# Index columns copied one chunk ahead in the gathers and scatters of a four-layer graph network

## Chip, cores and metric

One core of a Trainium2 chip. The metric is the device time of one execution in microseconds, as the median of several runs.

## What is computed

Four graph layers run one after the other on 100,000 nodes with 64 features and 50,000 edges. Each layer normalizes x over its features, clamps it at zero, computes messages over the edges and adds the result to x:

- layer 0: one-head attention (leaky ReLU, softmax over the edges of a target node), then tanh
- layer 1: four-head attention with edge features, batch normalization over all nodes, GELU
- layer 2: attention with queries, keys and values that get linear terms of the edge features
- layer 3: two rounds of messages through one of three matrices per edge type, summed by target node into a GRU cell, then normalization over all nodes

```
h = relu(layernorm(x)); x = x + L0(h, src, dst)
h = relu(layernorm(x)); x = x + L1(h, src, dst, edge_attr_16)
h = relu(layernorm(x)); x = x + L2(h, src, dst, edge_attr_18)
h = relu(layernorm(x)); x = x + L3(h, src, dst, edge_type, edge_weight)
```

The edges come sorted by target, so a segment sum is a running sum along the edge list, and only the last edge of each target writes its row.

## The kernel before

The edges are sorted and turned into lists of row numbers ahead of the layers (`prep_lists`); each list lies in the core's memory as 128 partitions by 392 columns, one column for 128 edges. The layers work on chunks of 512 edges (`CE`), that is four columns (`TPC`), so there are 98 chunks (`c.NCH`). The edge stages are named after their scopes: l0 (`conv_gat`), l1 (`conv_gatv2`), l2 (`conv_rpe`), l3a and l3b (`conv_rgcn`, the two rounds of layer 3).

In every edge stage GpSimd (POOL) runs `gather_scatter`. Its loop, written by `slots`, has one slot per chunk: gather chunk i (`Rows.gather`, L847) and scatter the chunk that lags behind by 6 (l0, l3b) or 7 (l1, l2) (`Scatter.scatter`, L874). l3a gathers only. At the head there are slots with a gather alone, at the end slots with a scatter alone. `slots` writes some turns out and puts the others into a hardware loop of four slots, in which chunk numbers are register values.

A gather has these steps, all on POOL's one queue: wait until the rows' buffer of the ring of four is free (`rows_free`, raised by the engine that has read chunk i-4); copy the chunk's four index columns into a small buffer `num` of another ring of four (L851); wait for the copy (L852); issue four indirect DMAs of 128 rows each (L855). In l2 there are two lists, so two copies and eight DMAs. A scatter waits until the DMAs that read its index buffer four chunks ago have ended, copies the columns into `snum` (L877), waits for the copy (L878) and for the result (`out_ready`, L879), and issues four indirect DMAs (L881).

A wait is written by `hold` (L195): a wait on a semaphore and a nop (L198) behind it, so that the wait stands in an instruction of its own.

The compute engines take a gathered chunk through two or three more slots: VectorE normalizes (h), TensorE transposes and multiplies, ScalarE does exponentials and copies, VectorE does the running maximum and sums as scans. VectorE waits for the gather's DMAs (`Rows.wait`); the engine that writes a result buffer waits until its scatter of four chunks ago has landed (`Scatter.free`). SyncE (SP) loads masks and stores fill rows through its own DMA queue.

Of the kernel before, what the change touches and what calls it, by code (L numbers as in the profile page):

```python
# [33 lines left out]
TPC = 4  # L34
# [116 lines left out]
def following(c, k):  # L151

    if k is None or k.last:
        return None
    if isinstance(k.t, int):
        return Chunk(k.t + k.u, 1 - k.u, c.NCH)
    return Chunk(k.t + k.u, 1 - k.u, c.NCH, k.r + (1 if k.q == 3 else 0), (k.q + 1) % 4)
# [7 lines left out]
def slots(eng, total, lags, body, step=None):  # L165

    turns = total // 2
    head = 1 + -(-lags // 2)  # L170
    head += (turns - 1 - head) % 2

    def turn(t, pair=None):
        for u in range(2):
            if step:
                step.restart(u, pair is None and t == 0)
            ks = []
            for lag in range(lags + 1):
                uu, tt = (u - lag) % 2, t + (u - lag) // 2
                if pair is not None:  # L180
                    ks.append(Chunk(pair * 2 + tt, uu, total, pair + tt // 2, 2 * (tt % 2) + uu))
                else:
                    ks.append(Chunk(tt, uu, total) if 0 <= tt < turns else None)
            body(*ks)

    for t in range(head):
        turn(t)
    with eng.Fori(0, (turns - 1 - head) // 2) as pair:
        for i in range(2):
            turn(head + i, pair)  # L190
    for t in range(turns - 1, turns + -(-lags // 2)):
        turn(t)


def hold(eng, sem, n):  # L195

    eng.wait_ge(sem, n)
    eng.nop(nofuse=True)  # L198
# [636 lines left out]
class Rows:  # L835
# [8 lines left out]
        self.rows_free = s.sem("rows_free")  # L844
        self.per = 16 * TPC * len(lists)

    def gather(self, pool, k):  # L847
        if not k.round:
            hold(pool, self.rows_free, k.n - 4)
        for m, (_, _, _, lst) in enumerate(self.lists):  # L850
            pool.tensor_copy(self.num[k.q][:, m, :], lst[:, bass.ds(k.i * TPC, TPC)]).then_inc(self.num_ready, 1)  # L851
        hold(pool, self.num_ready, k.n * len(self.lists))  # L852
        for m, (table, w, at, _) in enumerate(self.lists):
            for j in range(TPC):
                pool.indirect_dma_start(self.buf[k.q][:, j, at:at + w], None, table,  # L855
                                        bass.IndirectOffsetOnAxis(ap=self.num[k.q][:, m, j:j + 1], axis=0)
                                        ).then_inc(self.gathered[k.q], 16)
# [5 lines left out]
class Scatter:  # L863
# [7 lines left out]
        self.snum_ready = s.sem("snum_ready")  # L871
        self.out_ready = s.sem("out_ready")

    def scatter(self, pool, k):  # L874
        if not k.round:
            hold(pool, self.scattered[k.q], 16 * TPC * k.r)
        pool.tensor_copy(self.num[k.q][:], self.lst[:, bass.ds(k.i * TPC, TPC)]).then_inc(self.snum_ready, 1)  # L877
        hold(pool, self.snum_ready, k.n)  # L878
        hold(pool, self.out_ready, k.n)  # L879
        for j in range(TPC):  # L880
            pool.indirect_dma_start(self.table, bass.IndirectOffsetOnAxis(ap=self.num[k.q][:, j:j + 1], axis=0),  # L881
                                    self.out[k.q][:, j, 0:self.cols], None, bounds_check=self.rows - 1, oob_is_err=False
                                    ).then_inc(self.scattered[k.q], 16)
# [18 lines left out]
def gather_scatter(pool, c, rows, sct, lag):  # L902

    def body(*ks):
        if ks[0]:
            rows.gather(pool, ks[0])
        if sct and ks[lag]:
            sct.scatter(pool, ks[lag])
    slots(pool, c.NCH, lag if sct else 0, body)
    if sct:  # L910
        sct.done(pool, c.NCH)
# [1214 lines left out]
```

## Time and profile before

| what | value |
|---|---|
| median of 3 runs | 8312.51 us (8312.29 to 8321.82) |
| the profiled execution | 8383.41 us, its span 8381.7 us |
| mean granted TensorE clock | 0.66 of full speed |
| busy share of the span | POOL 65%, VectorE (DVE) 62%, TensorE (PE) 48%, ScalarE (ACT) 29% |
| stage l0 | 867 to 2200 us of the span |
| stage l1 | 2210 to 3510 |
| stage l2 | 4205 to 5990 |
| stage l3a | 5998 to 6790 |
| stage l3b | 6813 to 8012 |

The rest of the span is preparation (up to 867 us), work on whole node tables between l1 and l2, and the last pass over the nodes. Busy shares leave out waits, semaphore and register instructions and the issuing of DMAs by other queues; an indirect DMA on POOL counts as busy while POOL writes its descriptors, not while rows move. "Idle before" is the time in which an engine did nothing ahead of an instruction, with what ended it; "issue" means that the profile shows no one. An engine's sequencer, which reads instructions and waits on semaphores ahead of the engine itself, is shown with a q (POOLq).

### The profile page before, as it was taken

What the parts mean: (1) busy time and instruction counts of PE and PEld (TensorE: products, weight loads), DVE (VectorE), ACT (ScalarE), POOL (GpSimd) and SP (SyncE); (2) the same over time, 40 slices, a digit from 0 to 9 for tenths busy, and PEclk for the clock granted to TensorE, in tenths of its full rate; (3) what the DMA queues carried; (4) which work ended last, traced back from release to release, by engine and by line L of the source; (5) the groups of instructions that cost most, each with busy time, mean ns of one, the idle gap of its engine ahead of it and who ended that gap; (6) DMA issues with size and microseconds to landing.
All of it is one profiled execution on the core that took longest, in us unless ns stands there. A gap on an engine that the chain in (4) does not pass through costs nothing. (4 is left out here: it accounts for less than half of the span.)

```text
span 8381.7 us, 70561 instructions
## 1 busy us (share of the span) xinstructions
PE 3982.8 (48%) x11974; PEld 2131.2 (25%) x11974; DVE 5215.8 (62%) x9194; ACT 2429.3 (29%) x5053; POOL 5419.2 (65%) x5757
## 2 busy tenths in 40 slices
PE   0000444444376666400046666666577766666610
PEld 0000111111133333200024444444343433333300
DVE  4338766666487777699246666666555556555544
ACT  0001333333344444333023333333222222222200
POOL 5760677777577777688767777777445546666643
PEclk9999655555576666655555555555688888777755
DMA  2222222222343443377211111111122222121256
GB/s 73 72 69 105 69 67 64 66 66 64 79 115 102 103 102 101 108 210 216 51 33 42 42 42 42 42 42 42 43 63 65 65 49 43 40 40 41 40 162 210
DMA packets 846543, 647.68 MB, mean 77 GB/s; under 512 B 656112, under 2 KB 684269, under 8 KB 846271
## 3 DMA queue, kind: packets, MB, share of 16 engines
q1 hardware_dynamic: 691399, 463.53, 19.3%
q0 software_dynamic: 150560, 157.85, 8.4%
q10 hardware_dynamic: 4512, 25.60, 0.9%
q14 instruction: 59, 0.48, 0.0%
q8 instruction: 13, 0.21, 0.0%
HBM read 385.69 MB, written 274.56 MB: 79 GB/s over the span
## 5 line engine op out<-in xcount | busy, mean ns | idle before, releaser
L855 POOL DMA_INDIRECT l_rows<-x,l_num x1176 | 1188.6, 1011 | 461.3 <-issue 394.8
L1543 POOL DMA_INDIRECT er_edge_rows<-eat,all_perm x392 | 539.2, 1376 | 144.8 <-issue 131.4
L881 POOL DMA_INDIRECT o<-l_out,l_snum x392 | 465.9, 1188 | 193.2 <-issue 184.0
L855 POOL DMA_INDIRECT l_rows<-in_x,l_num x392 | 460.9, 1176 | 181.0 <-issue 103.6
L881 POOL DMA_INDIRECT xh<-l_out,l_snum x392 | 393.2, 1003 | 236.8 <-issue 178.8
L881 POOL DMA_INDIRECT x<-l_out,l_snum x392 | 420.9, 1074 | 183.8 <-issue 92.2
L881 POOL DMA_INDIRECT g<-l3b_out,l3b_snum x392 | 400.1, 1021 | 182.0 <-issue 148.7
L855 POOL DMA_INDIRECT l3b_rows<-g_rows,l3b_num x392 | 391.9, 1000 | 182.9 <-issue 130.9
L1086 POOL DMA_INDIRECT pre_src_rows<-in_x,all_idx_src x392 | 390.9, 997 | 164.8 <-issue 131.5
L855 POOL DMA_INDIRECT l3a_rows<-xh,l3a_num x392 | 380.9, 972 | 170.6 <-issue 100.2
L1713 PE MATMUL l_p_ea<-all_ident,l_ea 128*32 128x128 f32 x392 | 99.0, 406 | 726.6 <-ACT l_ea L1628 706.5
L1272 PE MATMUL l_p_hT<-all_ident,l_h 128*128 128x128 f32 x392 | 109.3, 434 | 612.2 <-DVE l_h L671 612.2
L428 PE MATMUL prep_ptk<-all_ident,prep_key 128*128 128x128 f32 x72 | 20.1, 435 | 700.1 <-DVEq L375 351.0
L821 PE MATMUL l_p_sums<-all_ident,l_sums 128*128 128x128 f32 x1176 | 317.8, 424 | 50.5 <-DVE l_sums L783 33.1
L675 ACT ACTIVATE l_n_sq<-l_n_cen 128x512 f32<-128x512 f32 (+1 forms) x392 | 223.4, 570 | 396.0 <-DVE l_n_cen L662 233.4
L1731 PE MATMUL l_p_score<-l_vT,all_w_head 68*128 68x512 f32 x196 | 200.4, 1126 | 268.2 <-issue 142.7
L1990 PE MATMUL l3b_p_gate<-all_w_gate,l3b_acc 128*128 128x256 f32 x784 | 308.9, 563 | 18.6 <-DVEq L1941 11.0
L1740 PE MATMUL l_p_qkv<-all_w_rpe,l_eaT 19*128 19x128 f32 x784 | 310.5, 497 | 0.0
L1982 PE MATMUL l3b_p<-all_ident,l3b_hm 128*128 128x128 f32 x392 | 145.3, 383 | 339.4 <-DVEq L1934 265.7
L1739 PE MATMUL l_p_qkv<-all_w_qkv,l_hT 128*128 128x128 f32 x784 | 296.2, 482 | 5.7 <-issue 4.8
L303 ACT ACTIVATE prep_pay<-prep_pay 128x512 f32<-128x512 f32 x136 | 85.7, 630 | 713.8 <-DVEq L389 360.0
L1990 PE MATMUL l3a_p_gate<-l3a_w_gate,l3a_acc 128*128 128x256 f32 x784 | 262.5, 494 | 56.7 <-DVEq L1941 56.6
(383 smaller groups left out, 12681.5 us busy)
## 6 DMA issues: line engine op xcount, KB each, us to landing
l_far<-far_d SPq DMA_DIRECT2D x196, 256.0 KB
x<-ts_row SPq DMA_DIRECT2D x31, 812.5 KB
d_xrow<-x SPq DMA_DIRECT2D x31, 812.5 KB, 4.5
l_far<-far_s SPq DMA_DIRECT2D x98, 256.0 KB
o<-l_fill_o SPq DMA_DIRECT2D x97, 256.0 KB
g<-l_fill SPq DMA_DIRECT2D x97, 256.0 KB
xh<-l_fill_h SPq DMA_DIRECT2D x97, 256.0 KB
ts_xin<-in_x SPq DMA_DIRECT2D x31, 800.0 KB
```

The costliest lines, as they stand in the source:

```text
L675: act.activation(self.sq[:], self.cen[:], ACT.Square).then_inc(self.squared, 1)
L821: ins = pe.transpose(self.p_sums[:, j * P:(j + 1) * P], self.sums[k.u][:, j * P:(j + 1) * P], c.ident[:])
L855: pool.indirect_dma_start(self.buf[k.q][:, j, at:at + w], None, table, bass.IndirectOffsetOnAxis(ap=self.num[k.q][:, m, j:j + 1], axis=0)) ...
L881: pool.indirect_dma_start(self.table, bass.IndirectOffsetOnAxis(ap=self.num[k.q][:, j:j + 1], axis=0), self.out[k.q][:, j, 0:self.cols], N ...
L1086: pool.indirect_dma_start(c.src_rows[:, t, :], None, x, bass.IndirectOffsetOnAxis(ap=c.idx_src[:, t:t + 1], axis=0)).then_inc(c.src_gather ...
L1272: ins = pe.transpose(p_hT[:, j * P:(j + 1) * P], h[:, j, :], c.ident[:])
L1543: pool.indirect_dma_start(c.edge_rows[:, t, :], None, eat, bass.IndirectOffsetOnAxis(ap=c.perm[:, t:t + 1], axis=0)).then_inc(c.edges_gath ...
L1731: pe.matmul(p_score[:], c.w_head[:], vT[k1.u][:], start=True, stop=True).then_inc(m["scored"], 1)
L1739: pe.matmul(p_qkv[:, at], hT[:, at], c.w_qkv[:], start=True, stop=False)
L1740: ins = pe.matmul(p_qkv[:, at], eaT[0:19, at], c.w_rpe[:], start=False, stop=True)
L1982: pe.transpose(p_01[:, cols], hm[:, j, 0:P], c.ident[:])
L1990: ins = pe.matmul(p_gates[:, j, :], acc[k1.u][:, j * P:(j + 1) * P], w_gate[:], start=True, stop=True)
```

## The change

The index copies are taken out of their place between the wait for a free buffer and the present chunk's DMAs. A gather or scatter of chunk i now copies the columns of chunk i+1, in front of its own DMAs, and waits for the copy of chunk i, which was issued in the slot before. The first chunk of a stage copies its own columns as well; the last copies none. Because a copy now comes before the next chunk's wait for a free row buffer, the gather's copy has a wait of its own: for the DMAs that read this index buffer four chunks earlier (`gathered`).

```diff
-    def gather(self, pool, k):
+    def copy_num(self, pool, k):
+        if not k.round:
+            hold(pool, self.gathered[k.q], self.per * k.r)
+        for m, (_, _, _, lst) in enumerate(self.lists):
+            pool.tensor_copy(self.num[k.q][:, m, :], lst[:, bass.ds(k.i * TPC, TPC)]).then_inc(self.num_ready, 1)
+
+    def gather(self, pool, k, nxt):
         if not k.round:
             hold(pool, self.rows_free, k.n - 4)
-        for m, (_, _, _, lst) in enumerate(self.lists):
-            pool.tensor_copy(self.num[k.q][:, m, :], lst[:, bass.ds(k.i * TPC, TPC)]).then_inc(self.num_ready, 1)
+        if k.start:
+            self.copy_num(pool, k)
+        if nxt:
+            self.copy_num(pool, nxt)
         hold(pool, self.num_ready, k.n * len(self.lists))
...
-    def scatter(self, pool, k):
+    def copy_num(self, pool, k):
         if not k.round:
             hold(pool, self.scattered[k.q], 16 * TPC * k.r)
         pool.tensor_copy(self.num[k.q][:], self.lst[:, bass.ds(k.i * TPC, TPC)]).then_inc(self.snum_ready, 1)
+
+    def scatter(self, pool, k, nxt):
+        if k.start:
+            self.copy_num(pool, k)
+        if nxt:
+            self.copy_num(pool, nxt)
         hold(pool, self.snum_ready, k.n)
         hold(pool, self.out_ready, k.n)
...
-            rows.gather(pool, ks[0])
+            rows.gather(pool, ks[0], following(c, ks[0]))
         if sct and ks[lag]:
-            sct.scatter(pool, ks[lag])
+            sct.scatter(pool, ks[lag], following(c, ks[lag]))
```

## Rows read from the trace of the kernel before

**Rows 1.** Busy time by stage (l0, l1, l2, l3b): stretch, length, busy us of each engine, clock, DMA, GB/s

```profile
867.00:2200.00 1333.00, 590.55 (x1176) 216.90 (x1176) 917.41 (x1862) 506.80 (x1177) 966.25 (x981) 0.53 0.23 66
2210.00:3510.00 1300.00, 851.23 (x2555) 396.27 (x2553) 969.66 (x1681) 532.10 (x1086) 903.23 (x983) 0.66 0.41 105
...
4205.00:5990.00 1785.00, 1123.30 (x3332) 703.02 (x3332) 1148.08 (x2058) 577.14 (x1471) 1240.22 (x1471) 0.52 0.15 40
...
6813.00:8012.00 1199.00, 773.80 (x2752) 452.74 (x2752) 701.77 (x1480) 320.78 (x592) 832.10 (x980) 0.77 0.20 41
```

**Rows 2.** Waits of POOL, whole span: who waited for whom, us in total, times, longest

```profile
POOL l3a_num L851 <- DVEq L1935: 204.1, 86, 3.7
...
POOL l_rows L855 <- POOL l_num L851: 143.9, 175, 0.8
...
POOL x L881 <- POOL l_snum L877: 90.3, 94, 1.0
...
POOL l3b_rows L855 <- POOL l3b_num L851: 52.0, 62, 0.9
...
POOL l_num L851 <- ACT all_idx_pos L1369: 31.8, 4, 17.7
...
POOL g L881 <- POOL l3b_snum L877: 27.2, 29, 1.0
```

**Rows 3.** Timeline of l0, POOL and VectorE: start, us, instruction, idle before

```profile
1402.03 1.28 DVE L783 TENSOR_TENSOR_SCAN l_sums<-l_ex,l_sums 128x512 f32<-128x512 f32 x1
...
1402.39 1.68 POOL L855 DMA_INDIRECT l_rows<-in_x,l_num  x1 [0.30 <-issue]
...
1405.95 0.42 DVE L656 TENSOR_REDUCE l_n_mean<-l_rows 128x4 f32<-128x256 f32 x1 [2.33 <-DMA l_rows<-in_x,l_num]
```

**Rows 4.** Timeline of l2, VectorE's product of queries and keys, two chunks

```profile
5201.88 0.29 DVE L1674 TENSOR_TENSOR l_prod<-l_qk 128x128 f32<-128x128 f32 x1 [3.15 <-issue]
...
5219.21 0.29 DVE L1674 TENSOR_TENSOR l_prod<-l_qk 128x128 f32<-128x128 f32 x1 [2.51 <-issue]
```

**Rows 5.** Timeline of l1, POOL: end of a gather, then a scatter, then the next gather

```profile
3004.94 0.94 POOL L855 DMA_INDIRECT l_rows<-x,l_num  x1 [0.30 <-issue]
3005.88 0.20 POOL L877 COPY l_snum<-all_scat_d 128x4 int32 x1
3007.03 1.01 POOL L881 DMA_INDIRECT o<-l_out,l_snum  x1 [0.95 <-issue]
...
3011.69 0.97 POOL L881 DMA_INDIRECT o<-l_out,l_snum  x1 [0.31 <-issue]
3012.66 0.20 POOL L851 COPY l_num<-all_idx_src 128x4 int32 x1
3013.69 1.01 POOL L855 DMA_INDIRECT l_rows<-x,l_num  x1 [0.83 <-issue]
```

**Rows 6.** The same slot, POOL's sequencer: lines 881 and 198, ns, first and last start

```profile
L881 POOLq MOVE  x4: 29/29/29, 3006.2 to 3007.9; - x4
...
L198 POOLq EVENT_SEMAPHORE  x1: 17/17/17, 3012.9 to 3012.9; - x1
```

**Rows 7.** Timeline at the start of l1, POOL

```profile
2210.45 0.61 POOL L1103 COPY l_fill_h<-all_zero_rows 128x512 f32<-128x512 f32 x1
...
2211.21 1.02 POOL L1351 DMA_INDIRECT l_end_rows<-x,all_idx_end  x1 [0.15 <-issue]
```

**Rows 8.** Timeline, VectorE's first step per chunk: l1 (19 chunks apart), l3b (16 apart)

```profile
2269.70 0.69 DVE L1408 TENSOR_REDUCE l_n_mean<-l_rows 128x8 f32<-128x512 f32 x1
...
2474.34 0.69 DVE L1408 TENSOR_REDUCE l_n_mean<-l_rows 128x8 f32<-128x512 f32 x1
...
6848.35 0.17 DVE L1924 COPY l3b_w<-all_wrel 128x12 f32<-128x12 f32 x1 [0.24 <-DVE l3b_gru_a L1768]
...
7015.72 0.17 DVE L1924 COPY l3b_w<-all_wrel 128x12 f32 x1 [0.37 <-DVE l3b_gru_a L1768]
```

**Rows 9.** POOL's indirect DMAs of l0, grouped: count, busy us, mean ns, idle before

```profile
L855 POOL DMA_INDIRECT l_rows<-in_x,l_num x392 | 460.9, 1176 | 181.0 <-issue 103.6 <-POOL l_num L851 77.4
...
L881 POOL DMA_INDIRECT x<-l_out,l_snum x392 | 420.9, 1074 | 183.8 <-issue 92.2 <-POOL l_snum L877 90.3 <-DVE l_out L1253 1.0
```

## The prediction

> **What bounds the kernel now.** I read the busy time by stage first, then what GpSimd (POOL) waited for, then single slots of its timeline, then VectorE's pace. A slot is one turn of the loop: the gather of chunk i and the scatter of chunk i-6 or i-7. [Rows 1] give the four stages that both gather and scatter. Per chunk (98 of them) l0 takes 1333/98 = 13.6 us, l2 18.2 and l3b 12.2; l1 takes (1300 - 32)/98 = 12.9 without the 31.8 us in which POOL waited at its head for ScalarE [rows 2]. [Rows 2] also say who made POOL wait: other engines only in l3a (204.1 us, for VectorE to free the row buffers) and at that head of l1. Otherwise POOL waits for itself, each time the first indirect DMA of a group for the index copy just ahead of it: 0.82 us in l_rows (143.9/175), 0.96 in the x scatters (90.3/94), 0.84 and 0.94 in l3b. So in l0, l1 and l3b POOL never rests and nobody holds it: it is the bound. [Rows 3] show the other side of that: VectorE sits 2.33 us until the gather has landed.
>
> In l2 POOL is as full, but a second loop is as long. VectorE's product of queries and keys starts at 5201.88 and again at 5219.21 [rows 4], 17.33 us apart, each time after 2.5 to 3.2 us for which no DMA is named: by the code it waits there for ScalarE's copy of TensorE's product of that chunk, which itself needs VectorE's h. That ring holds no POOL work, so l2 is bound by compute, with POOL at its heels. l3a is bound by compute outright (those 204.1 us).
>
> **The change, part by part.** Arithmetic and number of copies and DMAs stay the same. Each stage's first slot holds two sets of copies, its last none.
>
> *The gap after the copy.* [Rows 5], one slot of l1: the DMA group ends at 3005.88, the copy starts at once (0.20 us), the scatter's first DMA starts 0.95 us after the copy; at 3012.66 the same for the gather, with 0.83 us. Between DMAs of a group lie 0.30 us. [Rows 6] show why: the instruction behind the wait ran at 3012.9, right after the copy's end (3012.86), and the DMA began 0.8 us later, at 3013.69. That is the sequencer preparing the DMA, paid in the open because it stood still until the copy was over. Where it doesn't stand still it is ahead: its four register moves for the scatter's four DMAs ran between 3006.2 and 3007.9, while the first was still running. After the change the semaphore was raised a slot earlier, the sequencer passes the wait while POOL works on the former group, and the DMA is queued when the copy ends. The nearest row of that state is [rows 7]: at the start of l1 a copy ends at 2211.06 and a DMA with no wait between them starts at 2211.21, 0.15 us. I take 0.15. The bounds are 0.30, the gap between queued DMAs [rows 5], and 0.83, the gap as it is.
>
> Savings per stage, where POOL is the bound: l0 98 x (0.82 - 0.15) + 98 x (0.96 - 0.15) = 66 + 79 = 145 us. l1: 0.68 and 0.80; its first 7 slots are set by compute (the 31.8 us above), so 91 x 0.68 + 98 x 0.80 = 140 us. l3b: 98 x 0.69 + 98 x 0.79 = 145 us.
>
> *Is compute fast enough to follow?* [Rows 8] have VectorE's pace where it was still catching up with POOL and thus free of it: l1 (2474.34 - 2269.70)/19 = 10.8 us per chunk, l3b (7015.72 - 6848.35)/16 = 10.5. POOL would need 12.9 - 1.5 = 11.4 in l1 and 12.2 - 1.5 = 10.7 in l3b. l1 follows; l3b only just, so I take 135 of its 145. In l0 POOL would need 12.1, and the 2.33 us wait per chunk shows room for the 1.5.
>
> *Contention.* VectorE stretches POOL's work: in [rows 3] a DMA lasts 1.68 us and ends 0.76 us after a scan of 1.28 us did. Over l0 gathers average 1.18 and scatters 1.07 us [rows 9] against 0.94 and 0.97 unstretched [rows 5]; 392 x 0.24 + 392 x 0.10 = 133 us of stretch. What hits an open gap today costs nothing; the gaps removed are 1.5 of 13.6 us, so some 133 x 0.11/0.89 = 16 us more would be hit. I charge 35 us for the three stages (bounds 0 and 70).
>
> *The wait for the older copy.* Before copying for chunk i+1 POOL now waits until the DMAs that read that index buffer, those of chunk i-3, have landed: one more wait and nop per gather (for scatters the wait exists today and moves one chunk forward). The last gather of [rows 3] ends at 1404.07 and VectorE starts on its rows at 1405.95, so landing takes 1.9 us, against three slots. The wait is met; its instructions run on the sequencer while the former group runs, so I cost it at nothing. Without that cover one more wait costs the 0.13 us by which the scatter's gap (two waits) exceeds the gather's [rows 5]. Queued behind it on POOL are all DMAs of the slot; SP's queue is not touched.
>
> *l2 and l3a:* nothing. POOL would reach its limit of four chunks ahead and wait there for compute.
>
> Sum: 145 + 140 + 135 - 35 = 385 us. The profiled execution took 8383.4 us (span 8381.7); the runs' median is 8312.5, 0.85% less. Scaling 385 by that changes it by 3 us, so I subtract it from the median: 8312.5 - 385 = 7927.5, about 7928.
>
> **The rivals.**
> *The gap stays (slower).* If the 0.8 us after a copy belong to the copy itself (a DMA is prepared only once the engine is empty), nothing is gained, and each gather pays 0.13 us for its new wait: 3 x 98 x 0.13 = 38 us, 8351. It decides if the mean gap comes out at 0.83 or more. For it: every gap behind an index copy is that long today. Against: [rows 6, 7]. Chance 0.06.
>
> *Contention takes it.* If one more scan per slot blocks a DMA as in [rows 3], where it cost 1.68 - 0.94 = 0.74 us, that is 3 x 98 x 0.74 = 218 us, so a gain of 167: 8146. For it: VectorE's work is started by POOL's landings, so the two keep a fixed phase and a hit repeats in every slot. Against: with POOL busy throughout, most scans hit something already. The Trainium skill, page "SBUF — State Buffer", section "Who interferes with whom", speaks against this change here: a VectorE instruction with two SBUF inputs and a GpSimd instruction that reads SBUF block each other for the whole instruction, whoever came second. The row agrees (the DMA ran on past the scan it overlapped); by that rule a blocked DMA could cost up to the scan's full 1.28 us. Chance 0.12.
>
> *Compute takes over.* If compute, without its slack, needs 11.5 us in l3b and 12.0 in l1, they give 98 x 0.7 = 69 and 98 x 0.9 = 88 instead of 135 and 140: gain 145 + 69 + 88 - 35 = 267, 8046. For it: l3b's margin is 0.2 us. Chance 0.12.
>
> *l2 gives too.* POOL's slot there is 1785/98 us with head and drain, and its ring 17.33; if POOL holds it back by some 0.3 us, 98 x 0.3 = 29 us more: 7898. Chance 0.08.
>
> *No effect:* the queue is not as deep as I read it and the sequencer meets each DMA late anyway: 8312. Chance 0.02.
>
> **How the numbers follow.** The forecast has what is left, 0.60. With gaps of 0.30 it loses 6 x 98 x 0.15 = 88 us (8016), with 70 us of contention another 35 (8051); with that and part of a compute limit it reaches 8100, my upper end. Downward, no added contention (35) and l2's 29 give 7864, and 0.05 us off each group's first DMA (1.01 against some 0.96 us) another 29: lower end 7835. Left out are the rivals at 8146, 8312 and 8351, together 0.20. A measurement of this kernel can tell about 0.2% (17 us) from no change. Faster: 0.60 + 0.12 + 0.12 + 0.08 = 0.92; same 0.02; slower 0.06.
>
> **What would show it.** Right: the first DMA of each group starts 0.15 to 0.30 us after the copy; POOL's slots fall to about 12.1, 11.4 and 10.8 us in l0, l1 and l3b; in l2 and l3a POOL waits more and the stage lasts as long. Wrong: gaps still near 0.8 us; copies or DMAs stretched by as much as the gap lost; POOL waiting for VectorE or ScalarE in l1 or l3b; or l2 changing by more than 30 us.

## The result and the profile after

The kernel with the change took 8437.97 us (median of 9 runs, 8386.92 to 8487.01), the kernel before, on the same chip, 8320.43 us (10 runs). The ratio over all these runs is 1.0114, 95% interval [1.0078, 1.015] (the two medians alone lie 1.4% apart): slower by 1.1%, where 4.6% faster was forecast.

The profiled execution of the changed kernel has a span of 8394.0 us, against 8381.7 before, only 12 us more. The table below resolves this: the one profiled execution of before happened to have a last pass over the nodes some 75 us longer than that of after. So stages are compared, not spans. Same view as [rows 1], of the kernel after, stages l0, l1, l2 and l3b:

```profile
871.00:2060.00 1189.00, 595.83 (x1176) 217.13 (x1176) 916.95 (x1861) 507.27 (x1177) 975.32 (x978) 0.53 0.26 73
2075.00:3400.00 1325.00, 844.22 (x2553) 384.96 (x2553) 976.93 (x1682) 530.04 (x1085) 876.46 (x978) 0.65 0.40 103
4102.00:5886.00 1784.00, 1123.21 (x3328) 703.50 (x3328) 1150.16 (x2058) 577.04 (x1469) 1273.43 (x1463) 0.52 0.15 40
6729.00:8098.00 1369.00, 817.37 (x2752) 456.12 (x2750) 702.03 (x1474) 314.20 (x589) 831.56 (x979) 0.72 0.18 36
```

l0 fell from 1333 to 1189 us, l1 rose from 1300 to 1325, l3b from 1199 to 1369. In l3b the busy times of VectorE (702.03 against 701.77) and POOL (831.56 against 832.10) hardly changed; TensorE's rose by 44 us (817.37 against 773.80), at a mean granted clock of 0.72 of full speed against 0.77. So most of the 170 us added there is waiting, and the question is who waits for what.

**The gap did fall.** Timeline of the kernel after, POOL in l0, the place that answers to [rows 3] and [rows 5]:

```profile
1403.27 0.64 POOL L887 COPY l_snum<-all_scat_d 128x4 int32 x1
1404.08 1.01 POOL L897 DMA_INDIRECT x<-l_out,l_snum  x1 [0.17 <-POOL l_snum L887]
...
1408.92 0.21 POOL L852 COPY l_num<-all_idx_dst 128x4 int32 x1
1409.29 1.93 POOL L864 DMA_INDIRECT l_rows<-in_x,l_num  x1 [0.16 <-POOL l_num L852]
...
1415.30 0.63 POOL L887 COPY l_snum<-all_scat_d 128x4 int32 x1
```

0.17 and 0.16 us, where [rows 5] have 0.95 and 0.83. The slot is 1415.30 - 1403.27 = 12.0 us; its mean over l0 is 12.15 (13.62 before).

**What POOL waits for now.** Waits of the kernel after, POOL, whole span; the rows answer to [rows 2] (L852, L864, L897 are the former L851, L855, L881):

```profile
POOL l3b_num L852 <- DVEq L1951: 260.7, 42, 8.6
POOL l3a_num L852 <- DVEq L1951: 227.3, 89, 8.9
POOL l_num L852 <- ACT all_idx_pos L1385: 160.8, 36, 9.0
...
POOL l_rows L864 <- POOL l_num L852: 52.1, 146, 0.7
...
POOL x L897 <- POOL l_snum L887: 15.7, 92, 0.2
```

The two last rows are what is left of the gap, 0.36 and 0.17 us each time, where [rows 2] have 0.82 and 0.96. The first and the third are new: in l3b POOL waits 260.7 us for VectorE to free the row buffers, and in l1 160.8 us for ScalarE, where [rows 2] had none for l3b and 31.8 us for l1. POOL has become the one that waits, yet VectorE and ScalarE are not busier.

**What the compute engines wait for.** Waits of the kernel after in l3b (6729 to 8098 us), VectorE and ScalarE:

```profile
DVE l3b_gates L1977 <- DMA l_far<-far_d: 333.3, 43, 15.3
ACT l3b_h L1906 <- remote: 258.9, 33, 16.4
```

The kernel before has neither row in l3b. The first names a load of the attention's masks, which l3b never loads; by the code L1977 waits for TensorE's product `l3b_p_gate`. So the name is a wrong inference, and what ended the wait has to be read off the timeline. Kernel after, all engines, a stretch of l3b:

```profile
7047.87 0.27 PE L1999 MATMUL l3b_p<-all_ident,l3b_pair 128*128 128x128 f32 x1
7047.98 0.21 POOL L852 COPY l3b_num<-all_idx_pos 128x4 int32 x1
7048.35 1.02 POOL L864 DMA_INDIRECT l3b_rows<-g_rows,l3b_num  x1 [0.16 <-issue]
...
7048.77 3.49 PE L2006 MATMUL l3b_p_gate<-all_w_gate,l3b_acc 128*128 128x256 f32 x8 [0.63 <-DVEq L1957]
...
7053.78 1.01 POOL L897 DMA_INDIRECT g<-l3b_out,l3b_snum  x1 [0.17 <-issue]
7055.09 0.99 POOL L897 DMA_INDIRECT g<-l3b_out,l3b_snum  x1 [0.30 <-issue]
7055.89 0.60 ACT L1906 ACTIVATE l3b_h<-l3b_p 128x512 f32<-128x512 f32 x1 [10.51 <-issue]
...
7057.67 0.97 POOL L897 DMA_INDIRECT g<-l3b_out,l3b_snum  x1 [0.30 <-issue]
...
7060.87 1.22 DVE L1977 TENSOR_TENSOR l3b_gates<-l3b_p_gate,l3b_b_gate 128x1024 f32<-128x1024 f32 x1 [9.54 <-DMA l_far<-far_d]
```

TensorE's last transpose ends at 7048.14; ScalarE, idle all the while, starts to read it at 7055.89, 7.75 us later. TensorE's gate product ends at 7052.26; VectorE, idle too, takes it up at 7060.87, 8.6 us later. Meanwhile POOL issues indirect DMAs without a stop, and VectorE goes on 2.2 us after the last of them has ended (7058.64). Below, an idle time of VectorE or ScalarE of over 1 us that the profile puts down to "remote" or to the masks is called a **late signal**.

**Whose signals are late.** The timeline of l3b of this kernel tells it, from the end of the maker's last instruction to the start of the taker's, wherever the taker sat idle ahead of it. TensorE's transposes reach ScalarE (L1906) over 1 us late in 40 of 98 chunks, 11.8 us at most, and its gate product reaches VectorE (L1977) over 1 us late in 45 of 81, 13.1 us at most. From VectorE to TensorE (L1998, L2006) it takes 0.83 us at most in 132 hand-overs, from ScalarE to TensorE (L2011) 0.15 in 38, from ScalarE to VectorE (L1783) 0.03 in 98. In l3b of the kernel before, TensorE's same two hand-overs take 0.11 us at most. So in this stage only what TensorE hands on is late. The profile models TensorE's ends and cannot tell a product that is finished late from a signal that arrives late; in the trace the gate product's semaphore rises at 7060.85, 0.02 us ahead of VectorE's start.

**The same sign stood in the trace of before**, in stretches that the prediction did not look at. Kernel before, all engines, start of l2, where POOL fills its ring of four with 32 gathers:

```profile
4231.45 0.79 PE L1740 MATMUL l_p_qkv<-all_w_rpe,l_eaT 19*128 19x128 f32 x2
...
4237.82 0.94 POOL L855 DMA_INDIRECT l_rows<-x,l_num  x1 [0.31 <-issue]
4239.06 0.94 POOL L855 DMA_INDIRECT l_rows<-x,l_num  x1 [0.30 <-issue]
...
4244.52 0.38 ACT L1660 ACTIVATE l_qk<-l_p_qkv 128x256 f32<-128x256 f32 x1 [18.36 <-remote]
```

ScalarE takes up a product of TensorE 12.3 us after its end (4232.24), with a gather every 1.25 us on POOL.

**Where the time went, stage by stage.** A stage is counted here from the end of the last indirect DMA of the stage ahead of it to the end of its own last one, in the profiled execution (us); "sources" is the first gather, of x's rows in list order, which ends ahead of l0; the gather of edge rows between l1 and l2 has no column; the last pass is counted to POOL's last instruction:

| kernel | sources | l0 | l1 | l2 | l3a | l3b | last pass |
|---|---|---|---|---|---|---|---|
| before | 602.9 | 1595.6 | 1312.4 | 1791.9 | 785.4 | 1238.9 | 361.4 |
| after | 603.4 | 1456.7 | 1340.2 | 1801.3 | 797.4 | 1415.2 | 286.8 |
| e1_l0_only | 603.0 | 1461.0 | 1309.2 | 1797.2 | 788.2 | 1239.3 | 286.7 |
| e2_fresh_wait | 603.3 | 1595.0 | 1320.2 | 1790.2 | 792.1 | 1237.9 | 287.6 |
| e3_paced | 603.9 | 1529.2 | 1265.3 | 1812.5 | 791.5 | 1220.1 | 286.8 |
| e4_l3b_only | 603.2 | 1593.0 | 1298.1 | 1795.5 | 793.5 | 1418.2 | 286.4 |
| e5_best | 602.6 | 1463.8 | 1255.3 | 1811.6 | 787.5 | 1221.6 | 287.7 |
| e6_half_pads | 602.8 | 1597.8 | 1285.9 | 1814.4 | 794.2 | 1285.9 | 326.4 |
| e7_src_paced | 687.0 | 1340.4 | 1314.6 | 1814.8 | 787.4 | 1242.1 | 326.8 |
| e8_scatter_only | 603.4 | 1465.5 | 1271.9 | 1795.5 | 791.9 | 1309.6 | 326.6 |
| e9_best_src | 668.7 | 1205.4 | 1251.0 | 1794.6 | 789.2 | 1221.7 | 326.6 |
| e10_src_steps | 661.6 | 1346.3 | 1306.2 | 1796.5 | 791.4 | 1242.3 | 286.7 |
| e11_half_rows | 603.2 | 1600.1 | 1307.9 | 1804.6 | 785.2 | 1464.1 | 286.1 |

After against before: l0 -139, l1 +28, l2 +9, l3a +12, l3b +176, together +86 us, which is the 95 us that the ratio gives (8320 x 0.0114) within what single profiles tell. The last pass, which the change does not touch, varies between 286 and 361 us from profile to profile.

### The profile page after: what moved, and what is told of

The parts are those of the page before. It is cut to its first block and busy times, and to the rows that moved or that the text cites. A ratio compares the mean times of both kernels' runs of the same rounds, so it can differ in the third digit from the quotient of the medians.

```text
span 8394.0 us, 70899 instructions
## 1 busy us (share of the span) xinstructions
PE 4032.8 (48%) x11974; PEld 2127.8 (25%) x11974; DVE 5191.9 (62%) x9194; ACT 2425.8 (29%) x5053; POOL 5466.8 (65%) x5757
## 5 line engine op out<-in xcount | busy, mean ns | idle before, releaser
L864 POOL DMA_INDIRECT l_rows<-x,l_num x1176 | 1201.3, 1022 | 388.1 <-issue 347.0
L897 POOL DMA_INDIRECT xh<-l_out,l_snum x392 | 408.4, 1042 | 216.1 <-issue 149.1
L897 POOL DMA_INDIRECT o<-l_out,l_snum x392 | 445.9, 1137 | 140.9 <-issue 107.6
L864 POOL DMA_INDIRECT l_rows<-in_x,l_num x392 | 447.5, 1142 | 106.2 <-issue 91.6
L864 POOL DMA_INDIRECT l3a_rows<-xh,l3a_num x392 | 386.3, 985 | 154.1 <-issue 96.1
L897 POOL DMA_INDIRECT g<-l3b_out,l3b_snum x392 | 397.8, 1015 | 135.7 <-issue 105.9
L864 POOL DMA_INDIRECT l3b_rows<-g_rows,l3b_num x392 | 391.7, 999 | 136.6 <-issue 105.5
L897 POOL DMA_INDIRECT x<-l_out,l_snum x392 | 404.1, 1031 | 107.1 <-issue 91.4
L1977 DVE TENSOR_TENSOR l3b_gates<-l3b_p_gate,l3b_b_gate 128x1024 f32<-128x1024 f32 x98 | 120.0, 1224 | 388.4 <-DMA l_far<-far_d 333.3
L1998 PE MATMUL l3b_p<-all_ident,l3b_hm 128*128 128x128 f32 x392 | 139.8, 372 | 400.4 <-DVEq L1950 311.3
L2006 PE MATMUL l3b_p_gate<-all_w_gate,l3b_acc 128*128 128x256 f32 x784 | 314.0, 571 | 22.4 <-issue 13.1
L2006 PE MATMUL l3a_p_gate<-l3a_w_gate,l3a_acc 128*128 128x256 f32 x784 | 265.6, 498 | 61.0 <-DVEq L1957 55.5
```

Source lines behind the costliest of these rows:

```text
L1977: step(dve.tensor_tensor(gates[:], p_gates, b_gate[:].unsqueeze(1).to_broadcast([P, TPC, 4 * D]), ALU.add))
L1998: pe.transpose(p_01[:, cols], hm[:, j, 0:P], c.ident[:])
L2006: ins = pe.matmul(p_gates[:, j, :], acc[k1.u][:, j * P:(j + 1) * P], w_gate[:], start=True, stop=True)
```

## The experiments

**Theory,** as it stood before the runs: where POOL issues indirect DMAs densely, the signals between all the other engines arrive some microseconds late (the hand-overs of l3b above narrow this to TensorE's). The stops of 0.8 us that the change removes kept l1 and l3b from that density. **Rivals:** the wait for the older copy costs; the order of the instructions costs; VectorE and POOL get in each other's way.

**e1_l0_only.** Copies ahead in l0 alone:

```diff
+        self.ahead = s.name in ('l0',)
...
-        if k.start:
+        if k.start or not self.ahead:
             self.copy_num(pool, k)
-        if nxt:
+        if nxt and self.ahead:
             self.copy_num(pool, nxt)
```

> Copies one chunk ahead in l0 alone; all other stages as in the kernel before. Theory (dense issue): the change itself works, and what it loses is lost in l1 and l3b, where POOL then issues indirect DMAs less than about 1.45 us apart and TensorE's signals reach ScalarE and VectorE late. l0 stays at 1.5 us per DMA and keeps its gain: l0 lasts 1150 us instead of 1286, the run about 8312 - 138 = 8175 us. Rival (the added waits or the run-ahead of POOL's sequencer cost by themselves, wherever they are): at or above 8312.

8183.32 us, ratio 0.9846 [0.98, 0.9892]. l0 gives 1595.6 - 1461.0 = 135 us and keeps it; l1 and l3b are as before. So the gain of l0 is real, and the loss is made in the stages behind it.

**e4_l3b_only.** The same switch with `('l3b',)`.

> Copies one chunk ahead in l3b alone. Theory (dense issue): l3b alone reproduces its loss, 1369 instead of 1198 us for the stage, so the run is 100 to 176 us above the kernel before (100 if the last pass again takes 75 us less). Rival (l3b is slow only because of what the earlier stages left behind, or by chance of that one execution): l3b at 1070 to 1200 us.

8507.61 us, ratio 1.022 [1.0185, 1.0254]. l3b alone reproduces its loss, +179 us. Waits of this kernel in l3b, VectorE and ScalarE:

```profile
DVE l3b_gates L1979 <- DMA l_far<-far_d: 332.8, 42, 14.3
ACT l3b_h L1908 <- remote: 285.4, 30, 17.4
```

**e2_fresh_wait.** The change, with POOL waiting for the copy it has just issued, not for the older one. Order, copies and the wait for the gathers of chunk i-3 stay; the stop is back:

```diff
-        hold(pool, self.num_ready, k.n * len(self.lists))
+        hold(pool, self.num_ready, (k.n + (1 if nxt else 0)) * len(self.lists))
...
-        hold(pool, self.snum_ready, k.n)
+        hold(pool, self.snum_ready, k.n + (1 if nxt else 0))
```

> The changed kernel, but each group waits for the copy just issued (that of the next chunk) as well, so the sequencer stands still behind the copy as before; the wait for the older copy's DMAs stays. Theory (dense issue): gaps of 0.83 and 0.95 us come back, no late signals in l1 and l3b, time about that of the kernel before, 8310 to 8350 us. Rival (the wait for the older copy's DMAs costs): stays near 8440.

8345.96 us, ratio 1.0026 [1.0002, 1.0051]. Gain and loss are both gone: l0 1595.0, l3b 1237.9. So the order of the copies and the added wait together cost 0.51% (42 us) at most; it is the missing stop that brings both the gain and the loss. POOL in l3b of this kernel, timeline:

```profile
7105.21 0.21 POOL L852 COPY l3b_num<-all_idx_pos 128x4 int32 x1
7106.24 1.01 POOL L864 DMA_INDIRECT l3b_rows<-g_rows,l3b_num  x1 [0.83 <-POOL l3b_num L852]
```

**e3_paced.** The change as it is, and ahead of the copies a memset of a buffer that nobody reads, of 640 columns in a gather and 800 in a scatter (the edit of the gather; the scatter has the same). POOL's sequencer still runs ahead; only the rate is lowered:

```diff
+        if self.pad:
+            pool.memset(self.pad[k.u][:], 0.0)
         if k.start:
             self.copy_num(pool, k)
```

> The changed kernel with a memset of an unused tile on POOL ahead of each copy (640 columns in a gather, 800 in a scatter, by the memset rows of the trace some 0.63 and 0.77 us). No wait is added: the sequencer still runs ahead, but the groups lie as far apart as before. Theory (dense issue): late signals vanish, POOL slots of about 13.5, 12.8 and 12.2 us, time 8300 to 8350. Rival (run-ahead without a stop is the cause, not the rate): late signals in l1 and l3b stay, 8440 or more.

8236.68 us, ratio 0.989 [0.9856, 0.9924], below the 8300 to 8350 expected: l0, l1 and l3b each end up shorter than before, by 66, 47 and 19 us. POOL in l3b, timeline:

```profile
7050.40 0.79 POOL L895 MEMSET l3b_spad<- 128x800 f32 x1
7051.11 0.20 POOL L891 COPY l3b_snum<-all_scat_d 128x4 int32 x1
7051.49 1.01 POOL L903 DMA_INDIRECT g<-l3b_out,l3b_snum  x1 [0.17 <-POOL l3b_snum L891]
```

The gap is still 0.17 us, POOL has more work than before, and both rows of late signals are gone from l3b. More work on POOL makes l3b 195 us shorter than in the change (1220.1 against 1415.2) and l1 75 us (1265.3 against 1340.2). That rules out the sequencer's run-ahead by itself, and a busy POOL by itself, as the cause. TensorE's mean granted clock in l3b is 0.78 here: its fall to 0.72 in the change goes with the waiting.

**e6_half_pads.** Copies ahead in l1 and l3b alone, with pads of 320 and 400 columns.

> Copies ahead in l1 and l3b alone, with half the pads (320 and 400 columns), so about 0.5 us less per slot than in the paced kernel: POOL would issue at 1.43 to 1.44 us per DMA in l3b and 1.48 in l1. Theory with a rate as the point: l1 is clean (slot 11.8 to 12.0 us, stage about 1215 us), l3b shows late signals again and its stage is above the 1239 us of the old order. Rival (any pad ahead of the copies breaks the run-ahead, its length does not matter): both clean, l3b near 1180 us, time about 8150 us.

8355.23 us, ratio 1.0003 [0.9973, 1.0033]. l3b behaves as the theory said (late signals, 1285.9 us), and the rival that any pad will do is out for this stage. But l1 is late as well (54 times), where 1215 us was expected; it took 1285.9.

**e8_scatter_only.** l0 as in the change; in l1 and l3b only the scatter's copy goes ahead (`ahead` set for `('l0',)` in `Rows` and for `('l0', 'l1', 'l3b')` in `Scatter`).

> l0 as in the change; in l1 and l3b only the scatter's copy goes ahead, the gather keeps its own copy and its stop of 0.8 us, so POOL would issue at 1.43 us per DMA in l3b and 1.51 in l1. Theory with an average rate: l1 clean and 60 to 75 us shorter (stage about 1240 us), l3b at the edge, late signals in part and its stage 1200 to 1300 us. Rival (one real stop per slot is enough to let signals through): both clean, l3b near 1165 us, l1 near 1240 us, time about 8030 us.

8231.2 us, ratio 0.9846 [0.9795, 0.9897], all of it l0's and l1's: l1 gives 40 us, with 46 late signals where none were expected, and l3b loses 71 (1309.6), a little more than the edge that was expected. One real stop per slot does not let the signals through.

The runs together, for chunks 12 to 92 of a stage: the stretch without POOL's waits of over 1.2 us, divided by the indirect DMAs in it, and the late signals in it:

| stage, kernel | us per DMA | late signals | their us |
|---|---|---|---|
| l3b, e11_half_rows | 1.309 | 77 | 780 |
| l3b, after | 1.370 | 68 | 510 |
| l3b, e8_scatter_only | 1.405 | 66 | 438 |
| l1, after | 1.426 | 64 | 195 |
| l3b, e6_half_pads | 1.438 | 49 | 330 |
| l2, e7_src_paced | 1.461 | 7 | 11 |
| l1, e6_half_pads | 1.492 | 54 | 168 |
| l1, e8_scatter_only | 1.495 | 46 | 160 |
| l3b, e3_paced | 1.497 | 0 | 0 |
| l3b, before | 1.515 | 0 | 0 |
| l0, after | 1.519 | 0 | 0 |
| l1, e5_best | 1.535 | 0 | 0 |

Within l3b the loss grows as the spacing shrinks, and it is nothing from 1.497 us on. One number for all stages it is not: l2 has few late signals at 1.461, l1 many at 1.495. In l3b e6_half_pads, with a memset, and e8_scatter_only, without one, fall into the same order, and in l1 the two are alike (54 and 46 at 1.492 and 1.495): there the spacing counts and not what makes it.

**e11_half_rows.** e4_l3b_only with 64 instead of 128 rows in each DMA of l3b after the first chunks; the other half of each chunk's rows is left out (part of the edit of the gathers; the row numbers are halved in the same way, and the scatters have the same):

```diff
+        h = P // 2 if self.ahead and not k.round else P
...
-                pool.indirect_dma_start(self.buf[k.q][:, j, at:at + w], None, table,
+                pool.indirect_dma_start(self.buf[k.q][0:h, j, at:at + w], None, table,
```

> Copies ahead in l3b alone as in run e4_l3b_only, but after the first four chunks its gathers and scatters move 64 of the 128 rows (the other half of each chunk is left out). If what delays the signals is the number of rows that POOL has to write out for the DMAs, the late signals of run e4_l3b_only (67 of over 1 us between slots 12 and 92) are nearly gone, although the DMAs come as densely or more so, and the stage falls to VectorE's pace, 1050 to 1150 us. If it is the number of indirect DMA instructions, the signals come as late or later, and the stage stays at 1240 us or above.

8546.31 us (one run), l3b 1464.1 us, 77 late signals. POOL in l3b, timeline:

```profile
7112.51 0.94 POOL L901 DMA_INDIRECT g<-l3b_out,l3b_snum  x1 [0.17 <-issue]
7113.75 0.94 POOL L901 DMA_INDIRECT g<-l3b_out,l3b_snum  x1 [0.30 <-issue]
```

Half the rows take POOL 0.94 us, not half of the 0.97 to 1.02 us of a whole DMA in the stretch of the kernel after. The rows per microsecond were nearly halved, and the late signals grew. So it is not the rows or their bytes that make the delay; as far as this one run tells, it goes with the number of DMA instructions per time.

**e7_src_paced.** The kernel before, nothing of the change. Ahead of the layers POOL issues 392 source gathers on end (L1086), while VectorE and TensorE sort the edges; here a memset of 256 columns goes ahead of each, and POOL waits for the memset of four gathers ago:

```diff
         for t in range(c.NT):
+            if t > 3:
+                hold(pool, c.paced, t - 3)
+            pool.memset(c.src_pad[t % 4][:], 0.0).then_inc(c.paced, 1)
             pool.indirect_dma_start(c.src_rows[:, t, :], None, x, bass.IndirectOffsetOnAxis(ap=c.idx_src[:, t:t + 1], axis=0)
```

> The kernel before, with a POOL memset of 256 columns ahead of each of the 392 source gathers in the first stage, which POOL issues there back to back at 1.33 us each; nothing of the change is in it. Theory (dense issue delays every engine's signals, whatever the stage): the sorting levels beside the gathers fall from about 7.5 us to 2.5 to 4 us, and the stage is shorter by 100 to 190 us although its gathers take 80 to 100 us longer, time 8130 to 8220 us. Rival (the levels are slow there because of the gathers' memory traffic or shared ports): they stay slow for as long as the gathers run, and the time is the same or up to 100 us longer.

8200.2 us, ratio 0.979 [0.9724, 0.9857]. One instruction of each sorting level, grouped, from 100 to 500 us: kernel before, then e7_src_paced (the columns: count, ns least/median/most, first and last start):

```profile
L390 DVE TENSOR_TENSOR prep_swap<-prep_key x53: 424/426/500, 101.0 to 498.7; 128x256 int32<-128x256 f32 x53
...
  remote: 33.9, 15
```

```profile
L390 DVE TENSOR_TENSOR prep_swap<-prep_key x117: 424/426/482, 101.3 to 496.6; 128x256 int32<-128x256 f32 x117
```

The instruction takes the same 426 ns, but 117 levels are done where 53 were: one per 397.7/52 = 7.6 us before, one per 395.3/116 = 3.4 us here. In the kernel before VectorE waits for signals even between its own steps. The gathers end 84 us later (687.0 against 602.9), yet l0 ends 171 us sooner (687.0 + 1340.4 against 602.9 + 1595.6). Nothing of the change is in this kernel, and the same sign goes away when the DMAs are spread. The unchanged 426 ns speak against the rival that VectorE and POOL get in each other's way, as far as this instruction tells. Spacing and memset come together here, though, and this run cannot part them.

**e10_src_steps.** The same with 32 columns for the first 60 gathers, then 96, 160 and 208 for 60 each, then 256.

> The kernel before with a memset ahead of every source gather, of 32 columns for the first 60 gathers, then 96, 160 and 208 for 60 each, and 256 after that. Theory (the rate is what matters): with 32 and 96 columns, whose stops leave POOL at 1.2 to 1.3 us per gather, a sorting level still takes 6 us or more; from 208 columns on (1.4 us and more, with the gathers that take longer) it takes 2.5 to 3.5 us; 160 is between. Rival (any other instruction between two gathers lets the signals through): 2.5 to 3 us from the first gather on.

8126.08 us (one run). The grouped rows of L390, e10_src_steps, from 80 to 133 us (32 columns, a gather every 1.32 us), from 142 to 163 (32 columns, 1.36 us) and from 163 to 250 (96 columns, 1.46 us with the gathers that are stretched):

```profile
L390 DVE TENSOR_TENSOR prep_swap<-prep_key x10: 424/426/426, 93.9 to 129.1; 128x256 int32<-128x256 f32 x10
...
L390 DVE TENSOR_TENSOR prep_swap<-prep_key x7: 424/426/426, 142.7 to 160.8; 128x256 int32<-128x256 f32 x7
...
L390 DVE TENSOR_TENSOR prep_swap<-prep_key x19: 424/425/440, 164.4 to 248.3; 128x256 int32<-128x256 f32 x19
```

And the kernel before, from 340 to 430 us (a gather every 1.36 us):

```profile
L390 DVE TENSOR_TENSOR prep_swap<-prep_key x10: 424/426/488, 350.3 to 428.0; 128x256 int32<-128x256 f32 x10
```

The first stretch decides nothing: it has 10 levels here, 11 in the kernel before and 13 in e7_src_paced (3.9, 3.6 and 3.2 us per level), so VectorE is hardly held up in any of them, however dense the gathers. The second stretch has 32 columns still, and its levels take (160.8 - 142.7)/6 = 3.0 us, against (428.0 - 350.3)/9 = 8.6 us in the kernel before at the same mean spacing. So in the sort the spacing alone does not decide, and the rival, that another instruction between two gathers lets the signals through, is not ruled out there. It is not the whole account either: the 96 columns right behind give (248.3 - 164.4)/18 = 4.7 us. A delay that has to build up would fit both, as the kernel before has 3.6 us per level for the first 50 us of its gathers (from 80.5 us on) and 7.2 from 133 to 163 us; no run tests this. The 6 us or more that were expected with 32 and with 96 columns came in neither. The steps above have 3.2 to 3.6 us per level.

**e5_best and e9_best_src.** l0 ahead as in the change; l1 ahead with pads of 480 and 600 columns, l3b with 640 and 800; l2 and l3a in the old order. e9 adds the 256-column memset for the first 300 source gathers.

> Copies ahead in l0 without a pad, in l1 with pads of 480 and 600 columns and in l3b with pads of 640 and 800; l2 and l3a keep the old order. Theory (late signals only where POOL issues faster than about one DMA per 1.45 us): l0 gives its 135 to 140 us, l1 and l3b the 47 and 19 us of the paced kernel or a little more in l1, sum about 200 us, time 8100 to 8130 us, no late signals in any of the three. Rival (the loss belongs to the order of the instructions and the pads only happened to move it): l1 or l3b lose again as in the full change, 8250 us or more.

8127.68 us, ratio 0.9739 [0.9679, 0.9799].

> The kernel of run e5_best with the 256-column memset of run e7_src_paced ahead of the first 300 source gathers. Theory (both are the same effect, in two stages that do not touch): the first stage gives 160 to 190 us on top of run e5_best, so 7940 to 7980 us, about 0.955 of the kernel before. Rival (the two gains share something, such as a later stage that starts earlier and then waits): 8050 us or more.

7956.02 us, ratio 0.9545 [0.9499, 0.9591]: the two gains add up. Busy time by stage of e9_best_src, l0, l1 and l3b:

```profile
681.00:1874.00 1193.00, 589.69 (x1176) 216.76 (x1176) 916.86 (x1861) 507.33 (x1176) 980.07 (x978) 0.54 0.26 73
1889.00:3125.00 1236.00, 832.31 (x2553) 381.98 (x2553) 970.71 (x1682) 528.94 (x1085) 982.73 (x1173) 0.68 0.43 110
...
6439.00:7615.00 1176.00, 778.30 (x2750) 455.94 (x2749) 721.57 (x1480) 320.79 (x592) 961.69 (x1173) 0.78 0.20 41
```

POOL does 130 us more work in l3b than in the change (961.69 against 831.56), and the stage is 193 us shorter. It beats the kernel before and the changed one.

## Why the prediction was wrong

- **The gap after the copy:** right in mechanism and size where POOL waits for nobody else. 0.15 us was taken, 0.17 and 0.18 came on average in l0 (gather, scatter), from the sequencer running ahead as [rows 6, 7] suggested. Where POOL first waits for VectorE to free a row buffer, a larger gap is left: in l3b the waits for the gather's copy come to 31.1 us in 52 times, 0.60 us each.
- **l0's saving:** right. 145 us were summed up, ahead of contention; 139 came in the change, 135 alone.
- **The wait for the older copy at nothing:** right within the 0.51% of e2_fresh_wait, in which the order of the copies is included.
- **l2 and l3a at nothing:** +9 and +12 us, within the 30 us that the prediction allowed; l2 moves by up to 23 us between kernels that do not touch it.
- **"Is compute fast enough to follow?"** is the step that failed, and with it the savings of l1 and l3b: 140 and 135 us were forecast, -28 and -176 came (l1 lies between 1298 and 1315 us in the kernels that leave it as it was, so its loss is small and l3b's is the one that counts). The paces of [rows 8], 10.8 and 10.5 us per chunk, were read where POOL issued one DMA per 1.69 us (l1) and 1.54 us (l3b), and were used for a rate at which nothing had been measured. They were taken to be free of POOL because POOL was not what VectorE waited for; in fact the time in which TensorE's products reached VectorE and ScalarE depended on how densely POOL issued. In l3b POOL's 8 DMAs per slot would have come every 10.7/8 = 1.34 us, in l1 every 11.4/8 = 1.43. l0 stayed at 1.519 us per DMA: its gathers take 1.14 us on average, where l3b's take 1.00, and the copy ahead of its scatters 0.85, where l3b's takes 0.20.
- **Contention:** about right in size for l0, but not where it was looked for. l0's DMAs took less than in [rows 9], not more; rows of the kernel after, grouped:

```profile
L864 POOL DMA_INDIRECT l_rows<-in_x,l_num x392 | 447.5, 1142 | 106.2 <-issue 91.6
...
L897 POOL DMA_INDIRECT x<-l_out,l_snum x392 | 404.1, 1031 | 107.1 <-issue 91.4
```

  What paid was the copy ahead of the scatter. Kernel after, l0, VectorE and POOL:

```profile
1402.57 1.36 DVE L783 TENSOR_TENSOR_SCAN l_sums<-l_ex,l_sums 128x512 f32<-128x512 f32 x1
...
1403.27 0.64 POOL L887 COPY l_snum<-all_scat_d 128x4 int32 x1
```

  The copy, 0.2 us when nothing overlaps it, ends at 1403.91, with the scan (1403.93). It overlaps this scan in 86 of l0's 98 slots, in 45 before, and the 98 copies take 83.7 us, 40.9 before. That is 43 us more, against 30 us less on the DMAs (13.4 and 16.8) and 2 us less on the gather's copy: some 10 us net, near the 16 us estimated for l0. The Trainium skill, page "SBUF — State Buffer", section "Who interferes with whom", has a VectorE instruction with two SBUF inputs contend with a GpSimd instruction that reads SBUF. The copy and the scan, which ended together, agree with it; the DMAs, at 1142 and 1031 ns against 1176 and 1074, did not take longer for being closer. The fixed phase that the rival "Contention takes it" named did come, on the copy, but at some 0.4 us per slot of l0 (43/98) and not 0.74 in three stages.
- **The rivals:** the one that ended slower rested on the gap staying, and the gap fell. "Compute takes over" came nearest in form, POOL waiting for compute in l1 and l3b; but it let compute only withhold a gain, never become slower than it was. Among the signs of being wrong the prediction had named just that wait, and it is in the profile (260.7 and 160.8 us).

## What to carry to other kernels

A stop that looks like waste on the engine that issues DMAs can be what lets the signals between the other engines arrive in time: before closing it, work out the spacing of the DMAs that will result, and look in the trace for a stretch that already runs at that spacing (a ring being filled, a long row of gathers). If idle engines there take up finished work many microseconds late, close the stop only where the spacing stays wide, or put other work of that engine in its place. A pace taken from a trace holds for the conditions under which it was taken; "nobody waited for that engine" does not mean that the pace does not depend on it.

## What the runs showed of the hardware

- With dense indirect DMAs on GpSimd, what TensorE hands on reaches ScalarE and VectorE late, by 7.75 and 8.6 us in the stretch shown of l3b, while the hand-overs made by ScalarE and VectorE there take 0.83 us at most. In the sort VectorE's own dependent steps are held up (2.7 us at most at L390 with 392 gathers on end). Where it begins differs by stage: l3b is late at 1.438 us per DMA and clean at 1.497, l1 late at 1.495 and clean at 1.535, l2 nearly clean at 1.461; in the sort both were seen at 1.36.
- The time that GpSimd spends on an indirect DMA is the same within about 7% for 64 and 128 rows (0.94 against 1.01 us).
- By which path the DMAs hold up the signals stays open. The runs show that in l3b it goes by instructions and not by rows, and that a memset that widens the spacing too little does not help there; whether a memset between gathers helps by itself in the sort was not separated from its spacing and from the time that a delay may need to build up. Whether the DMAs' own completion signals or their issuing fill the path was not tried, nor whether recording has a part in it: every execution listed has a recorded span and clock.
